# Attention logits of a four-layer graph network: from transposes on TensorE to lines that come back from DRAM

### What is the reference?

```python
# layer 0: four attention heads, then one more over their concatenation, a feed-forward part and a norm
Wh = einsum('bnf,hfo->bhno', x, W);  f1 = einsum('bhno,ho->bhn', Wh, a[:, :O]);  f2 = einsum('bhno,ho->bhn', Wh, a[:, O:])
e = leaky_relu(f1[:, :, :, None] + f2[:, :, None, :], 0.01)
out = einsum('bhnm,bhmo->bhno', softmax(where(adj > 0, e, -1e9)), Wh)          # elu, heads side by side
out = elu(the same with W_out and a_out, one head);  y = ffn(out) + out;  return layernorm(y) * gamma + beta
# layer 1: eight heads of scaled dot-product attention under the mask, then Wo
# layer 2: deg * (x Wi + b) + adj (x Wj)
# layer 3: h = X W;  e = leaky_relu(h a0 + (h a1)^T, 0.2);  concat(softmax(e + mask) h, h)
```

### What does the change do?

The neighbour logits of stages A, C and E and the reciprocals of stage F leave SBUF as columns into small DRAM arrays and come back as lines that are broadcast over the partitions. SyncE does this from a list of steps of its own, with the loads and stores of the graphs among them, and waits for each store before it reads the line. The first-layer logits become eight more columns of the heads' projection (1032 columns in three thirds of 344 instead of two halves of 512), stored in 4-byte pieces, head by head; GpSimd adds the line and the own column. The transposes, their copies, the picking matmuls, the bf16 splits and the built operands go. The lists of steps of all engines are rearranged (not shown).

```diff
+SP_ORDER = """
+A_store.1:1 x_load:8 C_row:3 x_store:7 A_row.0:1 A_row.1:1 F_store:5 F_row:5 E_store:6 E_row:6 A_store.0:0 C_store:2
+""".split()
...
+        A_line = nc.dram_tensor("A_line", [GRAPHS, P * H0], F32, kind="Internal").ap()
+        C_line = nc.dram_tensor("C_line", [PAIRS, G * P], F32, kind="Internal").ap()
+        E_line = nc.dram_tensor("E_line", [PAIRS, G * P], F32, kind="Internal").ap()
+        F_line = nc.dram_tensor("F_line", [PAIRS, HPC, P * G * K], F32, kind="Internal").ap()
...
+            def A_store(g, p, s):
+
+                done(sp, "A_whc_f", g)
+                with nc.allow_non_contiguous_dma(reason="a line of every head"):
+                    sp.dma_start(A_line[g].rearrange("(h m) -> m h", h=H0), whs[:, g % SLOTS, H0:FC])\
+                        .then_inc(S[f"A_store{s}"], 16)
+
+            def A_row(g, p, s):
+
+                sp.wait_ge(S[f"A_store{s}"], 16 * (p + 1))
+                before(sp, "A_e", g - G + 1)
+                sp.dma_start(A_row_t[:, s, :], wide(A_line[g])).then_inc(S[f"A_row{s}"], 16)
...
+            def C_store(p):
+
+                both(sp, "B_whc", p)
+                with nc.allow_non_contiguous_dma(reason="one logit of every node"):
+                    sp.dma_start(C_line[p].rearrange("(g m) -> m g", g=G), wh2[:, :, D + 1]).then_inc(S["C_store"], 16)
+
+            def C_row(p):
+
+                sp.wait_ge(S["C_store"], 16 * (p + 1))
+                before(sp, "C_leaky", p)
+                sp.dma_start(C_row_t[:, :], wide(C_line[p])).then_inc(S["C_row"], 16)
...
+            def F_store(p):
+
+                done(sp, "F_recip", p)
+                sp.dma_start(F_line[p].rearrange("j (n q) -> n j q", q=G * K), F_rec[:, :, :, :].rearrange("p j g c -> p j (g c)"))\
+                    .then_inc(S["F_store"], 16)
+
+            def F_row(p):
+
+                sp.wait_ge(S["F_store"], 16 * (p + 1))
+                before(sp, "F_on", p)
+                at_first(p, sp, other_lows, WIJ)
+                sp.dma_start(F_rT_t[:, :], F_line[p].unsqueeze(1).to_broadcast([HPC, DH, P * G * K]))\
+                    .then_inc(S["F_row"], 16)
...
+            def A_e(g, p, s):
+
+                pool.wait_ge(S[f"A_row{s}"], 16 * (p + 1))
+                before(pool, "A_pT", g - G + 1)
+                row = A_row_t[:, s, :].rearrange("p (h m) -> p h m", h=H0)
+                own = whs[:, g % SLOTS, 0:H0].unsqueeze(2).to_broadcast([P, H0, P])
+                pool.tensor_tensor(A_l[:, s, :, :], row, own, ALU.add).then_inc(S["A_e"], 1)
...
-            def A_f(p):
-
-                done(pe, "A_low", p)
-                at_first(p, pe, wa_split, 4)
-                split_product(pA[:, 0, 0:W], [(*(w[:, k, :] for w in wa_hl), *(t[:, k * W:(k + 1) * W] for t in A_hT))
-                                              for k in range(K)]).then_inc(S["A_f"], 1)
...
+            def A_wh(part):
+
+                def step(g, p, s):
+                    cols, bank = third(part, s)
+                    done(pe, "A_low", p)
                     at_first(p, pe, wh_lows, 2)
...
+                    split_project(bank, A_hT, s, [w[:, :, cols] for w in wh_hl]).then_inc(S["A_wh_" + part], 1)
+                return of_graph(step)
...
-            def A_s(g, p, s):
-
-                done(pe, "A_fleft", p)
-                done(pe, "A_fright", p)
-                done(pe, "A_whc_lo" if s == 0 else "A_whc_hi", G * p + 1)
-                pe.matmul(pA[:, s, :], A_left[:, s * P:(s + 1) * P], A_right[:, s, :, :].rearrange("r h m -> r (h m)"),
-                          start=True, stop=True).then_inc(S["A_s"], 1)
...
-            def logits_transposed(dst, f3):
-
-                return pe.transpose(dst[:, 0:P // 2].bitcast(BF16), f3[:, :], ident_bf[:, :])
-
-            def neighbours_logits(dst, fT):
-
-                for s in range(G):
-                    last = pe.matmul(dst[:, s * P:(s + 1) * P], pick[:, s, :], fT[:, :], start=True, stop=True)
-                return last
...
-            def F_rT(p):
-
-                pe.wait_ge(S["F_rTc"], RT_OPS * p + 1)
-                for c in range(K):
-                    for s in range(G):
-                        last = pe.matmul(pF[:, 1, c * W + s * P:c * W + (s + 1) * P],
-                                         F_pick[:, s * K + c, :, :].rearrange("r j d -> r (j d)"), F_fT_t[:, :],
-                                         start=True, stop=True)
-                last.then_inc(S["F_rT"], 1)
```

More of the change, by code:

```diff
@@ L40 @@
[L40 to L44, removed]
@@ L82, in gnn_stack @@
     F3 = w_l3.shape[1]
-    QUAD = 32
+    FC = 2 * H0
+    THIRD = (FC + HD) // 3
+    assert 3 * THIRD == FC + HD and THIRD > FC + D
     SCALE = float(DH) ** -0.5
@@ L180, in gnn_stack @@
         F_pT = sb("F_pT", [P, G, HEADS_L1, P])
-        F_m, F_sum, F_rec = (sb(n, [P, G, HEADS_L1]) for n in ("F_m", "F_sum", "F_rec"))
+        F_m = sb("F_m", [P, G, HEADS_L1])
+        F_sum, F_rec = (sb(n, [P, HPC, G, K]) for n in ("F_sum", "F_rec"))
         wk_w, F_rT_t = sb("wk_w", [P, K, D]), sb("F_rT_t", [P, K * W])
-        F_f3, F_frest_t = sb("F_f3", [P, P], BF16), sb("F_frest_t", [P, G * HEADS_L1])
-        F_fT_t = sb("F_fT_t", [P, P], BF16)
         F_oT = high_low("F_oT", [P, K * W])
@@ L310, in wh_part, with third @@
         def wh_part(t, c):
-            return t[:, c, :, :].rearrange("p h d -> p (h d)")
+            if t is wh_w:
+                return t[:, c, :, :].rearrange("p h d -> p (h d)")
+            return t[:, c, FC:FC + HD]
+        THIRDS = {"f": (slice(0, THIRD), 0, 0), "m": (slice(THIRD, 2 * THIRD), 1, 0), "l": (slice(2 * THIRD, 3 * THIRD), 1, 1)}
+        def third(part, s):
+            cols = THIRDS[part][0]
+            return cols, pA[:, THIRDS[part][1 + s], 0:THIRD]
         def flat(t):
@@ L341, in _ @@
                 sp.dma_start(dst, src).then_inc(weights_loaded, 16)
-            for p in range(2, PAIR_SLOTS):
-                if p == STAGED.start:
-                    sp.wait_ge(wout_lows, 2)
+            for p in range(2, STAGED.start):
                 sp.wait_ge(x_loaded, 16 * p)
                 load(p)
[L347 to L351, removed]
@@ L352, in _, with staged_loads, x_load @@
-            for p in range(PAIRS - PAIR_SLOTS, PAIRS):
-                sp.wait_ge(stored, 16 * p)
-                store(p)
+            def staged_loads():
+                sp.wait_ge(wout_lows, 2)
+                for p in range(STAGED.start, PAIR_SLOTS):
+                    sp.wait_ge(x_loaded, 16 * p)
+                    load(p)
+            def x_load(p):
+                if p + PAIR_SLOTS < PAIRS:
+                    sp.wait_ge(stored, 16 * (p + 1))
+                    sp.wait_ge(x_loaded, 16 * (p + PAIR_SLOTS))
+                    load(p + PAIR_SLOTS)
@@ new lines, in E_store, with E_row @@
+            def E_store(p):
+                done(sp, "E_hc", p)
+                with nc.allow_non_contiguous_dma(reason="one logit of every node"):
+                    sp.dma_start(E_line[p].rearrange("(g m) -> m g", g=G), E_h_t[:, :, F3 + 1]).then_inc(S["E_store"], 16)
+            def E_row(p):
+                sp.wait_ge(S["E_store"], 16 * (p + 1))
+                before(sp, "E_leaky", p)
+                sp.dma_start(E_row_t[:, :], wide(E_line[p])).then_inc(S["E_row"], 16)
+            def F_store(p):
+                done(sp, "F_recip", p)
+                sp.dma_start(F_line[p].rearrange("j (n q) -> n j q", q=G * K), F_rec[:, :, :, :].rearrange("p j g c -> p j (g c)"))\
+                    .then_inc(S["F_store"], 16)
@@ new lines, in F_row @@
+            def F_row(p):
[4 more added lines that the diff above has]
+                    .then_inc(S["F_row"], 16)
+            rounds(sp, SP_ORDER, {
+                "x_store": store, "x_load": x_load, "A_store.0": A_store[0], "A_store.1": A_store[1],
+                "A_row.0": A_row[0], "A_row.1": A_row[1], "C_store": C_store, "C_row": C_row,
+                "E_store": E_store, "E_row": E_row, "F_store": F_store, "F_row": F_row,
+            }, {("A_store.0", 3): staged_loads})
@@ L373, in _ @@
                                pattern=[[-1, P]], channel_multiplier=1).then_inc(consts_built, 1)
[L374 to L392, removed]
             def wh_low():
@@ L467, in A_fleft @@
-            def A_fleft(p):
-                done(pool, "A_frest", p)
-                before(pool, "A_s", G * p)
-                at_first(p, pool, adj_ready, ADJ_READY)
-                pool.tensor_scalar(A_left[:, :], A_f_t[:, :].bitcast(F32), left_keep[:, 0:1], left_ones[:, 0:1],
-                                   ALU.mult, ALU.add).then_inc(S["A_fleft"], 1)
-            def A_fright(p):
-                done(pool, "A_frest", p)
-                before(pool, "A_s", G * p)
-                at_first(p, pool, adj_ready, ADJ_READY)
-                f = A_f_t[:, :].bitcast(F32).rearrange("p (g m) -> p g m", g=G)
-                for h in range(H0):
```

(104 more changed lines are left out.)

235 lines of the change are left out of this document (70 added, 165 removed).

### What did one profiled run look like?

One profiled execution on the slowest core, in us unless ns is written; L12 is line 12 of the kernel. 1 busy time (PEld: TensorE's weight loads), 2 busy tenths in 40 slices (PEclk: granted clock), 3 DMA queues, 4 the chain that ended last, 5 costly groups with the idle time before them and its releaser, 6 DMA issues.

```text
span 2600.1 us, 64265 instructions
## 1 busy us (share of the span) xinstructions
PE 2509.9 (97%) x21569; PEld 2313.4 (89%) x21569; DVE 2204.7 (85%) x8352; ACT 2107.7 (81%) x5836; POOL 1307.7 (50%) x2279
## 2 busy tenths in 40 slices
PE   4899999999999999999999999999999999999985
PEld 3789999999999999999999999999999999999864
DVE  5588888888888888888888888888888888988874
ACT  3788888888888888888888888888888888888853
POOL 4545555555455455455455455555545545545431
PEclk9999999999999999999999999999999999999987
DMA  4000000000000000000000000000000000000000
GB/s 135 1 2 16 12 18 18 10 18 18 10 18 18 10 18 18 10 18 18 9 18 18 14 14 18 17 11 18 18 10 18 18 10 18 18 9 14 9 9 13
DMA packets 41287, 44.29 MB, mean 17 GB/s; under 512 B 2816, under 2 KB 40448, under 8 KB 40832
## 3 DMA queue, kind: packets, MB, share of 16 engines
q1 hardware_dynamic: 40816, 39.14, 4.7%
q10 hardware_dynamic: 144, 1.05, 0.1%
HBM read 23.40 MB, written 16.78 MB: 15 GB/s over the span
## 4 chain that ended last, share of the span: by engine, by line
PE 92%; ACT 2%; DVE 2%; issue 2%; POOL 1%; SPq 1%; DMA 0%; DVEq 0%; ACTq 0%; POOLq 0%
PE pA L1119 15%; PE pB L1226 14%; PE pB L1119 10%; PE pB L1193 9%; PE pE L1119 7%; PE pC L1119 7%; PE pF L1347 4%; PE pF L1119 3%; PE pF L1360 2%; PE pA L1334 2%; PE pE L1110 2%; PE pE L1425 2%; PE pC L1269 2%; PE pA L1186 2%; PE pE L1410 1%
## 5 line engine op out<-in xcount | busy, mean ns | idle before, releaser
L707 ACT ACTIVATE F_s_t<-F_s_t,F_m 128x128 f32<-128x128 f32 x1024 | 318.9, 396 | 0.0
L496 POOL TENSOR_TENSOR C_hid_low<-C_hid_t,C_hid_high 128x512 fp32r<-128x512 f32 x64 | 83.5, 1304 | 452.9 <-ACT C_hid_high L573 452.9
L1226 PE MATMUL pB<-wout_high,B_h_high 128*128 128x258 f32 x1024 | 307.5, 300 | 1.7 <-DVE B_h_low L926 1.0
L1226 PE MATMUL pB<-wout_low,B_h_high 128*128 128x258 f32 x1024 | 290.5, 284 | 0.0
L1226 PE MATMUL pB<-wout_high,B_h_low 128*128 128x258 f32 x1024 | 289.2, 282 | 0.0
L1193 PE MATMUL pB<-probs,whs 128*128 128x128 f32 x2048 | 279.6, 280 | 1.9 <-ACT wh L647 1.1
L1193 PEld LDWEIGHTS pB<-probs,whs 128*128 128x128 f32 x2048 | 251.0, 193 | 3.5 <-issue 3.0
L1119 PE MATMUL pA<-wh_high,A_hT_high 128*128 128x512 f32 x512 | 224.2, 438 | 5.1 <-POOL wh_low L398 5.1
L490 POOL TENSOR_TENSOR B_h_low<-B_e,B_h_high 128x512 fp32r<-128x512 f32 x128 | 164.3, 1284 | 89.0 <-ACT B_h_high L640 89.0
L1226 PEld LDWEIGHTS pB<-wout_high,B_h_high 128*128 128x128 f32 x1024 | 193.8, 189 | 10.3 <-DVE B_h_low L926 1.6
L1119 PE MATMUL pA<-wh_low,A_hT_high 128*128 128x512 f32 x512 | 202.8, 396 | 0.0
(11 more groups left out here) (269 smaller groups left out, 9789.2 us busy)
## 6 DMA issues: line engine op xcount, KB each, us to landing
xs<-in_x SPq DMA_DIRECT2D x64, 256.0 KB, 2.7
out_x<-xs SPq DMA_DIRECT2D x64, 256.0 KB, 2.1
probs<-in_a_heads ACTq DMA_DIRECT2D x1, 1024.0 KB, 5.4
F_pT<-in_w_heads SPq DMA_DIRECT2D x2, 512.0 KB, 7.2
xs<-in_w_out SPq DMA_DIRECT2D x1, 1024.0 KB, 9.8
F_s_t<-in_wijT SPq DMA_DIRECT2D x1, 512.0 KB, 5.8
C_h_t<-in_a_out SPq DMA_DIRECT2D x1, 256.0 KB, 10.0
D_q_t<-in_w SPq DMA_DIRECT2D x1, 256.0 KB, 7.0
```

The lines of the kernel that those rows point to most:

```text
L707: last = act.activation(F_s_t[:, s, h, :], F_s_t[:, s, h, :], ACT.Exp, scale=-1.0, bias=F_m[:, s, h:h + 1])
L1226: last = pe.matmul(pB[:, 0, 0:D + 2], a, w[:, k, :], start=(k == 0 and i == 0), stop=(k == KH - 1 and i == 2))
```

### How fast was the old version?

| | |
|---|---|
| measured time, median of 3 | 2607.76 us (2606.41 to 2609.33) |
| span of the profiled execution | 2600.1 us |
| PE (matmul) busy | 2509.9 us, 97% |
| DVE, ACT, POOL busy | 2204.7, 2107.7, 1307.7 us |
| DMA queue q1 | 40816 packets, 39.14 MB, 4.7% of 16 engines' span |

### Faster or slower?

The changed kernel takes 3727.91 us (median of 4, 3722.12 to 3735.16) against 2608.55 us before: 1.43 times as long, with a 95% interval of 1.4278 to 1.4322.

A forecast was written before the change was run, and what follows sets the result against it. TensorE was taken as the bound: net 1.74 us less per pair, 111 us over 64 pairs, gave 2607.8 - 111 = 2497 us, with fewer hand-overs and longer fill and drain about cancelling. Predicted 2495 us, range 2440 to 2585.

The forecast's parts named there:

- the price of a store and a line: Round trips through DRAM: near 2.1 and 2.7 us as for whole pairs, five times per pair, 24 us in series.
- room on the queue: SyncE's one queue: 24 us of stores and lines in series fit inside a pair's 40 us.
- The way to the other side: 512-piece stores some 6 us dearer, twice per pair: queue over 40 us per pair, about 2750 us; slower had chance 0.16.
- TensorE's share of the sum: TensorE's stream per pair: 3968 columns or 1.78 us removed, 0.04 us added by the heads' projection, net 1.74 us.
- the forecast gain of 111 us: Whole kernel: net 1.74 us less TensorE stream per pair, over 64 pairs, taken off 2607.8 us.
- let VectorE lose copies: VectorE loses the copies that served the transposes; no size given.
- no engine overtake TensorE: VectorE, ScalarE and GpSimd all stay behind TensorE, busy 97% of the span before; VectorE 85%, ScalarE 81%.

### Why was the prediction wrong?

**The main cause.** The change stores logits to DRAM as 4-byte pieces that lie side by side, 512 for each graph in the first layer and 256 for each pair in stages C and E. In a round of the trace two of these stores took 7.6 and 11.1 us to complete, and such a store delays the transfers behind it: alone on the queue a load of 256 KB took 2.7 us, behind a dense store 12.4 us. With the same pieces, waits and order, but 64 bytes from piece to piece, the kernel took 2604 us instead of 3728, and without these stores 2603 us. In both of these runs the lines came from the input. With the dense stores left in, the lines from the input and no wait for a store in front of them, it took 3512 us; spreading the pieces from there, with the waits put back, brought 908 us. So the dense neighbours hold at least some 910 of the 1120 us that were lost. How the remaining 215 us divide between waiting for dense stores and reading a line back that was just stored (5.0 us alone, against 3.0 us for a line of the input) is not shown.

**The step that failed: the price of a store and a line.** The prediction took them from transfers of a whole pair, 2.1 and 2.7 us, which made 24 us for five of them in a pair's 40 us, and concluded that they stay hidden. In one round of the changed kernel the stores of stages E and C took 7.6 and 11.1 us and their lines 4.7 and 11.9 us. A store of 1 KB had been priced by one of 256 KB as if fewer bytes could not be slower; alone on the queue those 256 pieces took 8.8 us, the same pieces 64 bytes apart 1.6 us.

**The second fault in that step: room on the queue was the wrong test.** The question is which engine waits for the line in the order of its list. In the round that was followed, these four transfers come one after another through the in-order lists of ScalarE and SyncE, 35.3 us of 58.8 us; with the 23.5 us of engine work between them that is far more than the 38.5 us that a pair took before. In other rounds the load of a pair, stuck behind the stores for some 12 us, takes the place of a part of them. With the stores in place but nobody waiting for them in front of a line, the kernel still took 3512 us: most of the damage is done to what stands behind the stores in the queue. A load of 256 KB that takes 2.7 us alone took 12.4 us behind one.

**The way to the other side that the prediction named** was that the 512 pieces of a first-layer store take some 6 us more than a whole-pair store, 8 us in all, so that the queue runs full and the time is about 2750 us. That was the right family, and the price of such a store was near: 9.2 us alone. The 6 us were the author's estimate, which no row of the trace before shows. But it left out the stores of 256 pieces, and it counted time on the queue where latency stood in the round. Storing the first-layer logits in 16-byte pieces brought 251 us back, to 3477 us; the larger part of the loss was left, with the dense stores of the two other stages still in place.

**TensorE's share of the sum was right as work and wrong as time.** The prediction had 1.78 us less in TensorE's stream per pair. Summed over ten pairs of the trace before, from start to start, the removed steps held 1.97 us. But even without the small stores the pair took 38.4 us against 38.5, so the forecast gain of 111 us did not arrive. Other steps of TensorE stretched instead, from start to start, which includes the wait of the step that follows: its transposes of layer 1's exponentials from 1.66 to 2.69 us per pair, and the products with the heads from 3.46 to 3.85. The prediction let VectorE lose copies and had no engine overtake TensorE. By busy time none did (VectorE 36.0 us per pair, TensorE 37.4), but VectorE rose from 33.8 us instead of falling, and TensorE came to wait for it: the normalisation for layer 1 took 1.31 us on average instead of 0.47, beside GpSimd instructions of 1.3 us, and TensorE waited for it 0.5 us in every pair, right behind those transposes. The product with the reciprocals, which now reads its line in another order, took 1.09 us instead of 0.70 (that the order is the cause is not shown), and the division of the first layer's probabilities 0.91 instead of 0.70. Relieving VectorE by 1.7 us per pair took most of that wait away and brought 34 us, to 2570 us, so it explains a part of the lost gain. The remainder is not settled.

**The lower clock** came with TensorE's waits. The mean from 800 to 2000 us was 1.0 before, 0.84 with the change, and 1.0 again with the stores 64 bytes apart; TensorE was busy for 100%, 76% and 98% of that time. In a stretch of 11.8 us with TensorE busy for 2.1 the mean was 0.62, and it was still 0.50 in 6.0 us of work behind that, where a 512-column matmul cost 0.43 us instead of 0.23. How much of the round this makes was not separated.

### What carries over to other kernels?

The bytes do not price a store of small pieces to DRAM: 256 4-byte pieces side by side took 8.8 us for 1 KB, the same pieces 64 bytes apart 1.6 us, and the first-layer logits 9.2 us as 512 pieces of 4 bytes but 2.9 us as 128 of 16. Before a round trip through DRAM goes into a pipeline of in-order lists, follow who waits for it once round the lists: here the latencies and the engine work between them, added up, came to 58.8 us where a pair had taken 38.5. Work taken from the bounding engine need not shorten the period: here 1.97 us of TensorE's work went and 0.1 us of the period, while VectorE's normalisation for layer 1, now beside GpSimd instructions of 1.3 us, took 1.31 us instead of 0.47.

### What did the runs show of the hardware?

- 256 pieces of 4, 8, 16 and 64 bytes, each against the next, took 8.8, 3.5, 2.0 and 1.5 us from issue to landing; 256 pieces of 4 bytes, 64 and 512 bytes apart, took 1.6 and 1.5 us. Why neighbours cost is not shown. Distances between 4 and 64 bytes were not tried with 4-byte pieces.
- 4-byte pieces as such need not be slow: at 64 bytes from one to the next 256 of them took 1.6 us, side by side 8.8 us, and in the kernel the first-layer store of 512 of them landed in 2.1 us at 64 bytes.
- The delay of a dense store is not in the packets' records: while one of them was under way alone for 7.5 us, packets filled 4% of the DMA engines' time.
